# Attention maxima in two halves, with down products between the maximum steps

### Which function is being tuned?

```
x = x + layernorm(attention(layernorm(x)))       # 32 query heads, 8 key heads, D = 8, rope, causal
x = x + layernorm(swiglu(layernorm(x)))          # 256 -> 704 -> 256: gate, up, down
x = x + layernorm(rwkv(layernorm(x)))            # time mixing, channel mixing
x = x + layernorm(experts(layernorm(x)))         # 32 experts, 6 of them per token

def attention(x):
    q, k, v = rope(x @ Wq.T), rope(x @ Wk.T), x @ Wv.T
    att = where(causal, q @ k.T / sqrt(D), -inf)
    p = exp(att - max(att))                      # softmax
    return (p @ v / sum(p)) @ Wo.T
```

### Which lines change?

`negmax` is kept in two halves of eight head pairs, and each half is transposed, split and transferred by itself. An `nmsum` tile holds the sum over passes. In the first attention pass (`beside`) the steps of the second half are single heads in PSUM banks 6 and 7, put between the scores of pairs 0 to 5. In the other passes the first half is sent at step 36, and all 24 down products (`DOWN_AFTER = 0`) stand between steps 28 and 63. `nmparts` lies in `den` now, and the experts take their tile of -0.5 from the attention's.

```diff
-            DOWN_FROM, DOWN_AFTER = 28, 12
+            DOWN_FROM, DOWN_AFTER = 28, 0
+            beside = doA and not doB
+            HALF, SEND = STEPS // 2, STEPS // 2 + 4
+            AHEAD_MAX = 18
+            T1_BANK = 6 if beside else 5
 # sync engine
+                        def maxima(g):
+                            sp.wait_ge(*nm_s.to(g + 1))
+                            sp.dma_start(d["negmax"][:, g].rearrange("s i h t -> (i h) s t"), nmparts[0:64])\
+                                .then_inc(*nm_out.up(16))
+                            sp.wait_ge(*nm_out.to(16 * g + 16))
+                            for par in range(2):
+                                for s in range(2):
+                                    row = 64 * par + ROWS + s
+                                    src = d["negmax"][s, g].rearrange("i (j two) t -> two j i t", two=2)[par:par + 1]
+                                    sp.dma_start(qst[row:row + 1, 8 * g:8 * g + 8, :].rearrange("p j (i t) -> p j i t", t=P), src)\
+                                        .then_inc(*nm_in[g].up(16))
+                        maxima(0)
+                        if not beside:
+                            maxima(1)
                         for g in range(HKV):
+                            if beside and g == 2:
+                                maxima(1)
                             sp.wait_ge(*pv_rd.to(g + 1))
 # TensorE
+                    def turn_maxima(g, to):
+                        pe.transpose(psum[0:64, to, 0:P], negmax[:, g].rearrange("p i h -> p (i h)"), ident[:])\
+                            .then_inc(*nm_t.up(1))
+                    def one_for_max(n):
+                        s, par = HALF + n // 2, n % 2
+                        j, i = s // NT, s % NT
+                        if n >= 2:
+                            pe.wait_ge(*mx_rd.to(HALF + n - 1))
+                        pe.matmul(psum[:, 6 + par, 0:(i + 1) * P], qst[:, j, i * P:(i + 1) * P],
+                                  kst[:, par, j // 2, 0:(i + 1) * P], start=True, stop=True)
+                        pe.matmul(psum[:, 6 + par, i * P:(i + 1) * P], identb[:], causal[:], start=False, stop=True,
+                                  skip_group_check=True).then_inc(*mx_mm.up(1))
+                    def some_for_max(first, n):
+                        for i in range(first, min(first + n, 2 * HALF)):
+                            one_for_max(i)
 # in scores_for_max(s)
+                        if s == SEND:
+                            turn_maxima(0, 0)
+                            pe.wait_ge(*nm_s.to(1))
 # in scores(m)
+                        begun = AHEAD_MAX + 8 * m
+                        if m in (0, 8):
+                            pe.wait_ge(*nm_in[m // 8].to(64))
 # after the scores of each head of the pair, and after those of both
+                            if beside:
+                                some_for_max(begun + 3 * par, 3)
+                            if beside and m == 6 and par == 0:
+                                pe.wait_ge(*mx_rd.to(3 * HALF))
+                                turn_maxima(1, T1_BANK)
+                        if beside:
+                            some_for_max(begun + 6, 2)
 # in values(g)
-                        if g:
-                            pe.wait_ge(*pv_rd.to(g))
+                        pe.wait_ge(*(pv_rd.to(g) if g else nm_s.to(1 if beside else 2)))
 # the order on TensorE
-                    for s in range(STEPS):
+                    for s in range(HALF if beside else STEPS):
-                    if doA:
+                    if beside:
+                        some_for_max(0, 2)
+                        pe.wait_ge(*mx_rd.to(HALF))
+                        turn_maxima(0, 0)
+                        some_for_max(2, AHEAD_MAX - 2)
+                    elif doA:
                         pe.wait_ge(*mx_rd.to(STEPS))
-                        pe.transpose(psum[:, 4, 0:P], negmax[:].rearrange("p i h -> p (i h)"), ident[:]).then_inc(*nm_t.up(1))
+                        turn_maxima(1, T1_BANK)
                     if doB:
                         for i in range(N_DOWN - DOWN_AFTER, N_DOWN):
                             down_product(i)
-                    if doA:
-                        pe.wait_ge(*nm_in.to(64))
 # VectorE
+                    def one_maximum(n):
+                        s, par = HALF + n // 2, n % 2
+                        j, i = s // NT, s % NT
+                        dve.wait_ge(*mx_mm.to(HALF + n + 1))
+                        h = 2 * (j % 8) + par
+                        dve.tensor_reduce(negmax[:, 1, i, h:h + 1], psum[:, 6 + par, 0:(i + 1) * P], AX.X,
+                                          ALU.max, negate=True).then_inc(*mx_rd.up(1))
+                    def send_maxima(g, bank_at):
+                        rows, so_far = slice(0, 64), nmsum[:, g, :]
...
+                        dve.wait_ge(*nm_t.to(g + 1))
+                        linkA(dve.tensor_tensor(so_far, so_far, psum[rows, bank_at, 0:P], ALU.add))
+                        linkA(dve.tensor_copy(nmparts[rows, 0, :], so_far))
+                        dve.tensor_tensor(nmparts[rows, 1, :], so_far, nmparts[rows, 0, :], ALU.subtract).then_inc(*nm_s.up(1))
 # the order on VectorE
-                    for s in range(STEPS):
+                    for s in range(HALF if beside else STEPS):
                         if doA:
                             maximum(s)
+                        if doA and s == SEND - 2:
+                            send_maxima(0, 0)
...
+                    if beside:
+                        for n in range(2 * HALF):
+                            one_maximum(n)
+                            if n == 1:
+                                send_maxima(0, 0)
                     if doA:
+                        send_maxima(1, T1_BANK)
```

More of the change, by code:

```diff
@@ L174, in transformer @@
         vaug = sb("vaug", [P, NT, HKV, 32])
-        negmax = sb("negmax", [P, NT, HQ])
-        nmparts = sb("nmparts", [P, 2, P], BF16)
+        negmax = sb("negmax", [P, 2, NT, HQ // 2])
+        nmsum = sb("nmsum", [HQ * NT // 2, 2, P])
         hout = sb("hout", [P, 2, T])
@@ L182, in transformer @@
         den = sb("den", [P, P])[:]
+        nmparts = den.bitcast(BF16).rearrange("p (s t) -> p s t", s=2)
         stA = sb("stA", [P, NT, 6])
@@ L256, in transformer @@
             "ye": Scratch(flat(wck[:])).cut([P, AHEAD, C])[0:CAP],
-            "x6": kept + [x3[:]],
+            "mhalf": mhalf[:], "x6": kept + [x3[:]],
             "we": slots_of, "parts": parts, "norm": Scratch(flat(hBT[:])),
@@ L323, in first_constants @@
             dve.memset(qst[:].bitcast(F32), 0.0).then_inc(*stacks_set.up(1))
+            dve.memset(nmsum[:], 0.0).then_inc(*stacks_set.up(1))
             dve.memset(x2[:], 0.0).then_inc(*empty_set.up(1))
@@ L385, in transformer @@
         nm_t, nm_s = sem("nm_t"), sem("nm_s")
-        nm_out, nm_in = sem("nm_out"), sem("nm_in")
+        nm_out, nm_in = sem("nm_out"), [sem(f"nm_in{g}") for g in range(2)]
         sc_mm, sc_exp, sc_msk = sem("sc_mm"), sem("sc_exp"), sem("sc_msk")
@@ L1104, in maximum @@
                         to = 2 * (s % 3)
-                        dve.tensor_reduce(negmax[:, i, 2 * j:2 * j + 2], psum[:, to:to + 2, 0:(i + 1) * P], AX.X,
+                        dve.tensor_reduce(negmax[:, j // 8, i, 2 * (j % 8):2 * (j % 8) + 2], psum[:, to:to + 2, 0:(i + 1) * P], AX.X,
                                           ALU.max, negate=True).then_inc(*mx_rd.up(1))
+                    def one_maximum(n):
[7 more added lines that the diff above has]
+                        rows, so_far = slice(0, 64), nmsum[:, g, :]
+                        if g:
+                            dve.wait_ge(*nm_out.to(16))
+                        else:
+                            dve.wait_ge(*stacks_set.to(0))
+                            for i in range(2):
+                                dve.wait_ge(*nm_in[i].to(0))
+                        dve.wait_ge(*nm_t.to(g + 1))
+                        linkA(dve.tensor_tensor(so_far, so_far, psum[rows, bank_at, 0:P], ALU.add))
+                        linkA(dve.tensor_copy(nmparts[rows, 0, :], so_far))
+                        dve.tensor_tensor(nmparts[rows, 1, :], so_far, nmparts[rows, 0, :], ALU.subtract).then_inc(*nm_s.up(1))
                     def gate(m):
@@ L2199, in experts_and_sum @@
         c_v, c_var, c_rs, c_mr = sem("c_v"), sem("c_var"), sem("c_rs"), sem("c_mr")
-        c_mh, c_norm, c_out = sem("c_mh"), sem("c_norm"), sem("c_out")
+        c_norm, c_out = sem("c_norm"), sem("c_out")
         c_done = [sem("c_done0"), sem("c_done1")]
         small = tiles["norm"]
-        st, mv, ve, rs, mr, mh = (small.cut(shape) for shape in (
-            [P, TILES, 6], [P, TILES, 2], [P, TILES], [P, TILES], [P, TILES], [P, NT]))
+        st, mv, ve, rs, mr = (small.cut(shape) for shape in (
+            [P, TILES, 6], [P, TILES, 2], [P, TILES], [P, TILES], [P, TILES]))
+        mh = tiles["mhalf"]
         def groups(p):
```

(4 more changed lines are left out.)

### What does the profiler show before the change?

The page is one execution under the profiler, slowest core; times in us unless marked ns, Lnnn a source line. Parts: engine busy times, 40 slices in busy tenths (PEclk is TensorE's granted clock), DMA queues, the critical chain, the costliest instruction groups (busy, mean ns, idle before and its releaser), DMA issues.

```text
span 1122.4 us, 12816 instructions
## 1 busy us (share of the span) xinstructions
PE 808.8 (72%) x4532; PEld 491.6 (44%) x4582; DVE 698.5 (62%) x1446; ACT 374.5 (33%) x595; POOL 424.7 (38%) x510
## 2 busy tenths in 40 slices
PE   6164883887879968879699688796799549347830
PEld 2132332444424744444257334443387438336720
DVE  6296005587785378976864789666377796532317
ACT  2001851202762223037621230484214312134512
POOL 2000520111771312736712137366310554174756
PEclk9598997899989989999899899998899869757965
DMA  2695115000001310200013100001108100006876
GB/s 74 194 318 195 39 62 134 8 1 5 29 30 59 104 58 11 84 6 29 30 58 106 38 17 15 15 29 46 54 15 332 60 2 28 1 19 148 193 167 207
DMA packets 74663, 84.67 MB, mean 75 GB/s; under 512 B 15301, under 2 KB 59328, under 8 KB 74596
## 3 DMA queue, kind: packets, MB, share of 16 engines
q1 hardware_dynamic: 65544, 75.93, 21.4%
q0 software_dynamic: 8192, 6.74, 3.3%
q10 hardware_dynamic: 864, 1.18, 0.3%
HBM read 42.58 MB, written 42.40 MB: 76 GB/s over the span
## 4 chain that ended last, share of the span: by engine, by line
PE 37%; DVE 30%; POOL 9%; ACT 8%; DMA 6%; issue 6%; SPq 3%; ACTq 1%; POOLq 0%; DVEq 0%
DVE negmax L1105 12%; PE psum L592 7%; PE psum L727 5%; PE psum L602 4%; PE psum L627 3%; ACT probs L856 3%; PE psum L633 3%; POOL probs L971 3%; DVE stB L454 2%; DMA acc_d<-wck,bb 2%; DVE hB L470 2%; PE psum L614 2%; PE psum L707 2%; POOL rsB L954 2%; PE psum L1526 2%
## 5 line engine op out<-in xcount | busy, mean ns | idle before, releaser
L1105 DVE TENSOR_REDUCE negmax<-psum 128x2 f32<-128x256 f32 (+3 forms) x256 | 193.4, 817 | 26.2 <-PE psum L696 24.7
L971 POOL TENSOR_SCALAR_AFFINE_SELECT probs<-probs 128x256 f32<-128x256 f32 x256 | 143.3, 585 | 170.9 <-ACT probs L856 168.2
L856 ACT ACTIVATE probs<-psum 128x1024 f32<-128x1024 f32 x128 | 125.0, 1038 | 219.6 <-PE psum L707 218.9
L694 PE MATMUL psum<-kst,qst 128*128 128x128 bf16 (+3 forms) x489 | 114.0, 302 | 61.3 <-DMA qst<-probs 35.9
L727 PE MATMUL psum<-probs,vaug 128*32 128x512 f32 (+3 forms) x1024 | 87.0, 485 | 27.9 <-POOL probs L971 18.4
L694 PEld LDWEIGHTS psum<-kst,qst 128*128 128x128 bf16 x512 | 50.4, 99 | 122.8 <-issue 54.3
L696 PE MATMUL psum<-causal,identb 128*128 128x128 bf16 x512 | 99.4, 222 | 1.5 <-issue 0.2
L954 POOL TENSOR_TENSOR rsB<-veB,mhalf 128x4 f32<-128x4 f32 (+1 forms) x25 | 21.5, 860 | 186.4 <-DVE veB L465 186.4
L707 PE MATMUL psum<-qst,kst 128*128 128x384 bf16 (+2 forms) x357 | 69.5, 320 | 27.2 <-ACT probs L856 16.2
L727 PEld LDWEIGHTS psum<-probs,vaug 128*32 128x32 f32 x1024 | 33.1, 119 | 80.2 <-issue 54.0
L707 PEld LDWEIGHTS psum<-qst,kst 128*128 128x128 bf16 x384 | 31.3, 102 | 68.0 <-ACT probs L856 26.9
(11 more groups left out here) (384 smaller groups left out, 1602.4 us busy)
## 6 DMA issues: line engine op xcount, KB each, us to landing
heads_d<-hout SPq DMA_DIRECT2D x32, 256.0 KB, 2.0
probs<-in_we SPq DMA_DIRECT2D x18, 384.0 KB, 6.4
acc_d<-x SPq DMA_DIRECT2D x3, 2176.0 KB, 16.7
qst<-probs SPq DMA_DIRECT2D x42, 128.0 KB
slots_d<-x SPq DMA_DIRECT2D x1, 3468.0 KB, 15.6
big<-slots_d SPq DMA_DIRECT2D x32, 96.4 KB, 3.4
kst<-probs SPq DMA_DIRECT2D x42, 64.0 KB
hA<-in_x SPq DMA_DIRECT2D x4, 512.0 KB, 4.7
```

The costliest lines, as they stand in the source:

```text
L694: pe.matmul(psum[:, to, 0:(i + 1) * P], qst[:, j, i * P:(i + 1) * P], kst[:, par, j // 2, 0:(i + 1) * P], start=True, stop=True)
L856: act.activation(probs[:, at + par, 0:OWN], pflat[:, 1024 * par:1024 * par + OWN], ACT.Exp, scale=SCALE).then_inc(*sc_exp.up(1))
L971: pool.affine_select(out=blocks, in_=blocks, compare_op=ALU.is_ge, fill=0.0, base=0, pattern=[[0, 2], [1, P]], channel_multiplier=-1).then ...
L1105: dve.tensor_reduce(negmax[:, i, 2 * j:2 * j + 2], psum[:, to:to + 2, 0:(i + 1) * P], AX.X, ALU.max, negate=True).then_inc(*mx_rd.up(1))
```

### How long did it take before?

| | |
|---|---|
| measured, median of 3 (range) | 1126.41 us (1122.12 to 1130.23) |
| profiled execution, its own time; its span | 1124.12 us; 1122.4 us |
| busy: TensorE, VectorE, ScalarE, GpSimd | 808.8, 698.5, 374.5, 424.7 us |
| two-head maximum steps on VectorE | 256, 193.4 us busy; 414 / 819 / 1225 ns shortest, median, longest |
| first attention pass, VectorE's last maximum ends | 100.4 us |
| the same, first scores on TensorE | 107.58 us |
| share of the chain that ended last: `negmax` on VectorE | 12% |
| TensorE busy from 240 to 264 us (maximum steps of the second pass) | 19.02 of 24 us, VectorE 24.00 |

### What happened to the run time?

The edit cost 0.92% of the run time.

The changed kernel takes 1135.3 us (median of 5, 1132.57 to 1136.72) where the kernel before takes 1126.41 us: a ratio of 1.0092, 95% interval 1.0055 to 1.0129, 9 us slower. The profiled execution has a span of 1133.6 us, 11.2 us over the 1122.4 us of before.

| event | before | after | shift |
|---|---|---|---|
| first attention pass over (sync engine loads `x` again) | 158.99 | 177.38 | +18.4 |
| second pass over, same load | 343.71 | 359.06 | +15.4 |
| third pass over | 565.15 | 577.48 | +12.3 |
| fourth pass over | 783.39 | 795.98 | +12.6 |
| last early load of `wdown` | 884.13 | 897.73 | +13.6 |

A forecast was written before the change was run, and what follows sets the result against it. The prediction let two places carry the sum: the first attention pass, with its late maxima store and interleaved singles, and the down products in three later passes. +8 - 6 = +2 gave 1128 us, range 1117 to 1139.

The forecast's parts named there:

- +8 us in the first attention pass: First attention pass: 4 us won at the start, 11 lost in six pairs, 1 to 2 at the ninth; net 8 slower.
- The store behind the fills: First pass: the maxima's small store queues behind the table fills, first scores only at about 103.5 us, 4 won, not 20.
- The pace of the interleaved pairs: First pass, pairs 0 to 5: 46 single-head maxima at 0.6 us each between scores, about 29 us instead of 18, 11 lost.
- The second half's transfer: First pass: the trip of the second half of the maxima lets the ninth pair wait another 1 to 2 us.
- The later passes: Three later passes: 12 down products moved between steps, 4.8 us won minus 2.5 loop growth per pass, last less; 6 together.
- the transposes hold the scores: Later passes: scores need no longer wait for the transfer, but the transposes hold them; no size given.
- The way to a faster kernel: Singles keep VectorE's pace (22 us for 46), moved products cost nothing: about 1115 us; chance of over 1% faster 0.12.

### Why the size of the loss was missed, and what the cause is

**Forecast and outcome.** The prediction added +8 us in the first attention pass, 4 to 12, and -6 in the later ones to 1128 us, in a range of 1117 to 1139. The changed kernel took 1135.3 us, 9 slower than before. The direction and the range held, but the first pass alone lost 18.4 us, outside its own bounds; the total stayed inside the range because that is wide, and 3 us by which the final stage came out shorter, for which the prediction had no term, took off some of the miss. To that extent the total is luck.

**The main cause.** The loss comes from the first attention pass alone: +18.4 us there by the traces (158.99 to 177.38), and with that pass put back in the plain order the kernel took 1118.19 us instead of 1135.3. The change finishes the first half of the maxima at 79 us, but its store then stands behind the table fills (the transfers that clear the experts' tables): the sync engine issues them until 90.5, and the store lands at 101.6. All compute engines idle from 88 to 106. So the scores start only 1.6 us earlier than before, while the 46 single-head maxima left over, put between the scores, stretch six head pairs from 16.9 to 31.7 us. With the fills issued behind this transfer, and nothing else altered, the first exponential moved from 107.0 to 89.7 us and the kernel took 1118.04 us. The late transfer is thus what turns an about even exchange in this pass (over at 157.99 us beside 158.99 before) into a loss of 18.4 us. The maxima between the scores are the other half of that exchange: with all of them ahead of the scores and the transfer still late, the pass was over at 168.17.

**The store behind the fills.** The prediction said that it would queue, and this held. It expected the first scores at about 103.5 us, 4 us won; they came at 105.96, 1.6 won. The difference is that the fills' issue ended 2.3 us later than before (90.5 beside 88.2). By the other runs that is spread between traces and not the change's doing: in three further kernels that issue the fills at this place it ended at 87.2, 88.3 and 89.4. The one with 88.3 only puts 12 down products back and leaves this pass as it is; its first scores came at 103.86. So this step of the prediction held to within what one trace differs from the next. The Trainium skill, "DMA: Bandwidth & Descriptors", section "Queues, rings and completion order", says that on each DMA engine the descriptors are consumed in ring order. By that rule a store issued behind the fills by the same engine is begun behind them; the traces agree, with 11.07 us behind the fills, 2.01 us for the same store later in the pass, and 2.0 us with the fills moved behind it. They do not tell the order in the ring from DMA engines that are merely full, since no run issued the store from another engine.

**The pace of the interleaved pairs: the term that was mis-sized.** The prediction took 0.6 us for each of the 46 single-head maxima and 29 us instead of 18 for pairs 0 to 5, 11 lost. They took 31.7 instead of 16.9, 14.9 lost. A pair with eight singles takes 4.3 us even without value products (112.63 to 116.96), and 6.8 where they come in (116.96 to 123.75), since the next singles stand behind the value products in TensorE's program and VectorE has nothing to reduce meanwhile. With no single between the scores the same pairs took 16.9 us, as in the kernel before.

**The second half's transfer.** The prediction gave 1 to 2 us to the wait of the ninth pair for it. From pair 6 to pair 9 it was 3.5: TensorE waited 3.07 us for the load, and its granted clock was 0.86 over 140 to 152 us against 1.00 in the stretch before, so the products behind the wait ran partly at the lower of the two levels (1.2 and 2.4 GHz). The last value products of the pass added 1.7 (4.05 us for 32 beside 2.36), at a mean granted clock of 0.61 over 172 to 176.4 us. The plain order has this too (4.07 us), and the kernel with the fills moved does not (2.36), so it does not belong to the interleaving. The prediction had no term for the clock. Its first-pass total of +8 thus came out at +18.4: 2.4 from the start, 3.9 from the interleaved pairs, about 2 from the second transfer, 1.7 from the last value products; its +8 is itself rounded down from 8.5.

**The later passes.** The prediction said 4.8 us won behind the maxima, 2.5 lost in the steps, 6 us for three passes. In the second pass the two parts measured 5.1 and 2.4; over the stretch from the end of the first pass to the last load of `wdown` 4.8 us were won (725.1 to 720.4). By pass these are 3.0, 3.0 and nothing (0.3 lost) in the last of the three, and 1.0 lost from there to the load. With 12 products put back behind the steps that stretch took 727.3 us and the kernel 1141.78. So the moved products are worth 7 us, and the halving costs 2 of them. The mechanism held, and the size nearly. That the transposes hold the scores also held in the changed kernel, where TensorE waits 1.46 us for the norm in front of them; with the first pass put back in the plain order it waits only 0.25 us there. That an early start of the scores wins nothing by itself was not tried alone.

**The sum.** +8 - 6 should have given 1128 us; it was 1135.3. The way to a faster kernel, singles at VectorE's pace of 0.48 us, did not come about: even with nothing between them they took 0.58 us apiece, 62 from 77.5 to 113.2, most of it at a granted clock of 0.50. The rest of the 11.2 us between the two traces: +18.4 - 4.8 leaves 13.6; the final stage, whose compute instructions the change leaves alone but for one removed fill of a constant, shows -3.0 (115.4 to 112.4 us), and what follows it +0.6. The medians differ by 9 us and not 11.2, since the traced execution of the kernel before was 2.3 us faster than its median.

### What carries over to other kernels?

An early result is worth only what its transfer allows: look at what the issuing queue and the DMA engines hold at the new time, not at the time where the transfer stood before. Small work put into TensorE's program between the steps of a dependent chain was paid for with hand-overs here, 31.7 us for six pairs instead of 16.9; price it by the period of the chain, not by the sum of its busy times. And when a change has two parts in different stages, ask for each stage's shift by an event that both traces have: here 4.8 us won in the later passes and 18.4 lost in the first came out as 9 slower.

### What the chip showed that was not expected

TensorE kept the low clock through 30 us of work. In the kernel with all singles ahead (busy time by stretch, TensorE the first column, granted clock before the DMA share):

```profile
...
92.00:96.00 4.00, 3.43 (x16) 0.93 (x14) 3.30 (x8) 0.00 (x0) 0.00 (x0) 0.50 1.09 387
...
104.00:108.00 4.00, 3.22 (x13) 0.93 (x14) 3.15 (x9) 0.00 (x0) 0.00 (x0) 0.50 0.00 0
...
```

It counts as busy for 3.17 to 3.58 us of every 4 from 80 to 112 us, yet the granted clock stays at 0.50, 1.2 GHz. The clock fell between 76 and 80, after a stretch with 1.83 us busy. In the changed kernel the same pieces between scores ran at 1.00 from 112 us on, and the two-head steps of the kernel before ran at 1.00 with 2.33 to 2.90 us busy of every 4 (76 to 96 us). So the busy share by itself does not tell the clock; what does was not tried.

The final stage went by when the first pass had ended. It took 115.4 us before and 115.3 in the plain-order and the fills-behind kernels, whose first passes were over at 158 to 159 us, and 112.5, 113.2 and 112.4 in the three kernels where that was at 168 (singles ahead), 175 (12 products put back) and 177 (the changed one). TensorE was busy 68.8 to 68.9 us there beside 65.2 to 66.5; the granted clocks, 0.76 beside 0.78, 0.75 and 0.77, do not sort the two groups. Why an earlier stage should shorten this one was not tried, and six traces may show it by chance. Three microseconds between two single traces of this kernel are therefore not evidence for a change made elsewhere.
